# Rotations, gate products and down-bias rows of a fused attention and expert layer on another engine

### Which function is being tuned?

```python
Q, K, V = x @ Wq + bq, x @ Wk + bk, x @ Wv + bv
q_rot = concat([q_even * cos - q_odd * sin, q_even * sin - q_odd * cos])   # K the same
attn = softmax(where(causal, -inf, q_rot @ k_rot.T) / 8)
x = layernorm(x + (attn @ V) @ Wo + bo)
gate, up = min(g, 7), clip(u, -7, 7)                 # g, u: the halves of x @ W_gate_up[e] + bias
down = ((up + 1) * gate * sigmoid(1.702 * gate)) @ W_down[e] + down_bias[e]
x = layernorm(x + sum_e weight_e * down)
```

### Which lines change?

- Rotations 5 to 83 are issued by GpSimd; 0 to 4 stay on VectorE. The order within a slot is kept.
- EO becomes two buffers, so an evacuation waits for the rotation two before it.
- The gate's clamp and its two products go to GpSimd. The clamp now adds 1 as well, and the last step is a plain product. VectorE keeps the two evacuations G1 and U1.
- The down-bias loop of GpSimd, which ran in one piece ahead of the first loads of expert weights, is cut into 16 steps, one every 4 slots, behind those loads.
- MX is bf16 instead of f32. TABQ lies in a part of HB.

```diff
-    EO = sb("EO", [128, 1024], BF16)
+    EOS = [sb(f"EO{i}", [128, 1024], BF16) for i in range(2)]
-    MX = sb("MX", [128, 3 * 128], F32)
+    MX = sb("MX", [128, 3 * 128], BF16)
+    TABQ = HB[:, 3072:3840]
...
-        e.wait_ge(s_gu, 3 * x.i + 2)
-        e.tensor_scalar(U1, U1, -7.0, None, ALU.max).then_inc(s_gu, 1)
-
-    def dve_glu_tail(e, x):
+    def pool_glu(e, x):
+        e.wait_ge(s_gu, 2 * x.i + 2)
+        e.tensor_scalar(U1, U1, -7.0, 1.0, ALU.max, ALU.add).then_inc(s_up, 1)
         e.wait_ge(s_sg, 2 * x.i + 2)
         e.tensor_tensor(GL, SG[:, :], G1, ALU.mult).then_inc(s_gl, 1)
         e.wait_ge(s_gl, x.i + 1)
...
-        e.scalar_tensor_tensor(INTT[:, 256 * x.b:256 * (x.b + 1)], U1, 1.0, GL,
-                               ALU.add, ALU.mult).then_inc(s_int, 1)
+        e.wait_ge(s_up, x.i + 1)
+        e.tensor_tensor(INTT[:, 256 * x.b:256 * (x.b + 1)], U1, GL, ALU.mult).then_inc(s_int, 1)
...
@@ VectorE's program @@
-            for x in tail_at.get(k, ()):
-                dve_glu_tail(e, x)
...
             for x in rope_at.get(k, ()):
-                dve_rope(e, x)
+                if x.rope < 5:
+                    rotate(e, x)
...
@@ ScalarE's evacuation @@
-            if x.rope > 0:
-                e.wait_ge(s_rope, 3 * x.rope - 1)
+            if x.rope > 1:
+                e.wait_ge(s_rope, 3 * x.rope - 4)
...
@@ GpSimd's program @@
-        todo.setdefault(side + 6, []).append(("h1", 0))
+        for i in range(2 * NE):
+            todo.setdefault(side + 8 + 4 * i, []).append(("dnb", i))
...
         for k in range(len(od.slots)):
+            for x in rope_at.get(k, ()):
+                if x.rope >= 5:
+                    rotate(e, x)
+            for x in tail_at.get(k, ()):
+                pool_glu(e, x)
             for what, x in todo.get(k, ()):
...
+                elif what == "dnb":
+                    pool_dnb(e, x // 2, x % 2)
```

More of the change, by code:

```diff
@@ L301, in build_program @@
     TAB = [sb(f"TAB{i}", [128, 1536], BF16) for i in range(2)]
-    TABQ = sb("TABQ", [128, 768], BF16)
     P = [sb(f"P{i}", [128, 512], BF16) for i in range(3)]
-    EO = sb("EO", [128, 1024], BF16)
+    EOS = [sb(f"EO{i}", [128, 1024], BF16) for i in range(2)]
     T = sb("T", [128, 1024], BF16)
@@ L392, in build_program @@
     s_lse = sem("ln_sum")
-    s_lg = sem("ln_gate")
+    s_lg, s_up = sem("ln_gate"), sem("up_bounded")
     s_xb, s_dt, s_dm = sem("xbias"), sem("down_bias_part"), sem("down_bias")
@@ L420, in pe_bank @@
         elif y.kind == "G":
-            e.wait_ge(s_gu, 3 * y.i + 2)
+            e.wait_ge(s_gu, 2 * y.i + 2)
         elif y.kind == "D":
@@ L664, in dve_max, with rotate @@
             i.then_inc(s_m, 1)
-    def dve_rope(e, x):
+    def rotate(e, x):
         r = x.rope
@@ L687, in dve_rope @@
             e.wait_ge(s_rope, 3 * r)
-        even, odd = (EO[:, nq * i:nq * (i + 1)].unsqueeze(1).to_broadcast([128, 2, nq]) for i in range(2))
+        even, odd = (EOS[r % 2][:, nq * i:nq * (i + 1)].unsqueeze(1).to_broadcast([128, 2, nq]) for i in range(2))
         st2, t2 = (a[:, 0:2 * nq].rearrange("p (a c) -> p a c", a=2) for a in (st, T))
@@ L868, in act_unit @@
             e.wait_ge(s_u, x.u + 1)
-            if x.rope > 0:
-                e.wait_ge(s_rope, 3 * x.rope - 1)
+            if x.rope > 1:
+                e.wait_ge(s_rope, 3 * x.rope - 4)
             for half in range(2):
-                e.activation(EO[:, nq * half:nq * (half + 1)], aux[:, 512 * half:512 * half + nq], AF.Identity,
+                e.activation(EOS[x.rope % 2][:, nq * half:nq * (half + 1)], aux[:, 512 * half:512 * half + nq], AF.Identity,
                              bias=BKQ[:, col + half:col + half + 1]).then_inc(s_eo, 1)
@@ L964, in scalar_program @@
                 if part == 0:
-                    e.wait_ge(s_gu, 3 * x.i + 1)
+                    e.wait_ge(s_gu, 2 * x.i + 1)
                     if x.i > 0:
@@ L1027, in pool_piece, with pool_dnb @@
         e.dma_start(FW[:, 2048 * (pc % 4):2048 * (pc % 4 + 1)], src).then_inc(s_fw[pc % 4], 16)
+    def pool_dnb(e, ex, u):
+        row = XN[ex % 2]
+        a = ACC[:, 1024 * u:1024 * (u + 1)]
+        if ex + u == 0:
+            e.wait_ge(s_hb, 2)
+            e.wait_ge(s_cf, 5)
+        else:
+            e.wait_ge(s_dm, 2 * ex + u)
+        e.wait_ge(s_dnb[ex % 2], 16 * (ex // 2 + 1))
+        e.tensor_scalar(XN[2][:, :], row[:, :], COEF[:, 16 + 8 * u + ex:17 + 8 * u + ex], None,
+                        ALU.mult).then_inc(s_dt, 1)
+        e.wait_ge(s_dt, 2 * ex + u + 1)
+        e.tensor_tensor(a, XN[2][:, :], a, ALU.add).then_inc(s_dm, 1)
     def pool_program(e):
@@ L1081, in pool_program @@
                     e.dma_start(FW[:, :], io["wo"]).then_inc(s_wo, 16)
[L1082 to L1096, removed]
     def sp_x(e, n):
@@ L1167, in sync_program @@
         sp_x(e, 0)
-        e.dma_start(TABQ[:, :], io["tabq"][0]).then_inc(s_tabq, 16)
+        e.dma_start(TABQ, io["tabq"][0]).then_inc(s_tabq, 16)
         e.dma_start(MASKS, io["masks"]).then_inc(s_mk, 16)
@@ L1221, in sync_program @@
                     e.wait_ge(s_rope, 3 * od.find[("Q2", x - 1, 0, 0, 0)].rope + 2)
-                    e.dma_start(TABQ[:, :], io["tabq"][x]).then_inc(s_tabq, 16)
+                    e.dma_start(TABQ, io["tabq"][x]).then_inc(s_tabq, 16)
                 elif what == "xn":
```

### Where does the old version spend its time?

One profiled execution on the slowest core, in us unless ns is written; L12 is line 12 of the kernel. 1 busy time (PEld: TensorE's weight loads), 2 busy tenths in 40 slices (PEclk: granted clock), 3 DMA queues, 4 the chain that ended last, 5 costly groups with the idle time before them and its releaser, 6 DMA issues.

```text
span 3567.4 us, 62415 instructions; the slowest of 8 cores (3536.6 to 3567.4 us)
## 1 busy us (share of the span) xinstructions
PE 2697.4 (76%) x14400; PEld 1283.8 (36%) x14400; DVE 1964.2 (55%) x2429; ACT 1777.8 (50%) x3679; POOL 237.6 (7%) x209
## 2 busy tenths in 40 slices
PE   4257677785887877888888778888887777778885
PEld 2134344332343433433334333434343323333332
DVE  4223156564666645667666556566554666766722
ACT  1023322463555545655555556665565555555564
POOL 1000000072000000000000000000000011001001
PEclk8689899997999999999999999999998889989987
DMA  8655422323222223132222222222222121111112
GB/s 146 126 123 137 123 74 93 84 69 55 53 51 53 65 54 89 32 66 53 48 42 69 55 74 38 58 61 57 50 51 50 61 73 66 48 64 52 34 55 79
DMA packets 102555, 243.61 MB, mean 68 GB/s; under 512 B 13764, under 2 KB 63844, under 8 KB 95460
## 3 DMA queue, kind: packets, MB, share of 16 engines
q0 software_dynamic: 18864, 84.42, 14.7%
q1 hardware_dynamic: 83380, 155.19, 13.3%
HBM read 275.73 MB, written 48.38 MB: 91 GB/s over the span
## 4 chain that ended last, share of the span: by engine, by line
PE 56%; DVE 18%; issue 12%; ACT 5%; DMA 5%; POOL 2%; SPq 1%; DVEq 1%; ACTq 0%; POOLq 0%
PE CTX L599 11%; PE AUX L456 11%; PE S L580 10%; DVE MX L644 10%; PE AUX L533 8%; PE AUX L538 4%; PE AUX L551 3%; PE AUX L546 3%; ACT P L912 2%; PE AUX L557 2%; DVE CXB L703 2%; DMA KP<-ST 1%; ACT EO L872 1%; DMA q_d<-ST 1%; POOL XN L1093 1%
## 5 line engine op out<-in xcount | busy, mean ns | idle before, releaser
L644 DVE TENSOR_REDUCE MX<-AUX 128x2 f32<-128x1024 f32 (+3 forms) x1200 | 1338.1, 1137 | 712.6 <-PE AUX L456 524.7
L912 ACT ACTIVATE P<-S 128x512 bf16<-128x512 f32 (+9 forms) x2560 | 1259.2, 534 | 693.7 <-PE S L580 373.5
L599 PE MATMUL CTX<-P,VP 128*128 128x512 bf16 (+9 forms) x2560 | 918.6, 361 | 337.9 <-ACT P L912 174.7
L456 PE MATMUL AUX<-KP,QP 128*128 128x512 bf16 (+3 forms) x2400 | 727.9, 378 | 368.2 <-DVE MX L644 137.4
L580 PE MATMUL S<-QP,KP 128*128 128x512 bf16 (+9 forms) x2560 | 916.8, 362 | 3.7 <-issue 0.6
L599 PEld LDWEIGHTS CTX<-P,VP 128*128 128x128 bf16 x2560 | 254.2, 99 | 697.4 <-issue 519.2
L456 PEld LDWEIGHTS AUX<-KP,QP 128*128 128x128 bf16 x2400 | 190.1, 99 | 751.2 <-issue 706.8
L580 PEld LDWEIGHTS S<-QP,KP 128*128 128x128 bf16 x2560 | 253.7, 99 | 286.2 <-issue 70.0
L533 PE MATMUL AUX<-XT,WK 128*128 128x512 bf16 x768 | 198.9, 408 | 41.3 <-DMA XT<-x0T 37.2
L872 ACT ACTIVATE EO<-AUX,BKQ 128x512 bf16<-128x512 f32 (+1 forms) x168 | 104.7, 674 | 237.2 <-PE AUX L533 231.9
L538 PE MATMUL AUX<-WV,XT 128*128 128x256 bf16 x1536 | 193.2, 281 | 15.8 <-DVE MX L644 7.0
(11 more groups left out here) (93 smaller groups left out, 1778.8 us busy)
## 6 DMA issues: line engine op xcount, KB each, us to landing
XT<-xbf_d SPq DMA_DIRECT2D x44, 1024.0 KB, 5.3
FW<-gu POOLq DMA_DIRECT2D x64, 512.0 KB, 5.2
TAB<-tab SPq DMA_DIRECT2D x48, 384.0 KB, 6.2
FW<-dn POOLq DMA_DIRECT2D x32, 512.0 KB, 5.2
XN<-x SPq DMA_DIRECT2D x32, 512.0 KB, 4.4
out<-XN SPq DMA_DIRECT2D x32, 512.0 KB, 2.9
KP<-ST SPq DMA_DIRECT2D x192, 64.0 KB, 2.0
QP<-q_d SPq DMA_DIRECT2D x32, 260.0 KB
```

Of the source, the lines that this page charges most:

```text
L456: i = e.matmul(aux[:, 512 * hh:512 * hh + cols], qp[:, qbuf(s), h, 128 * qt:128 * (qt + 1)], kp[:, n % NSLOT, h, 0:cols], start=True, stop ...
L599: e.matmul(CTX[:, c0:nq], vp[:, n % NSLOT, kt % 4, VO[h]:VO[h] + 128], P[t % 3][:, c0:nq], start=first, stop=last).then_inc(s_pv, 1)
L644: e.tensor_reduce(mx[:, m, 2 * p:2 * p + 2, qt, c], aux[:, :].rearrange("p (b n) -> p b n", b=2)[:, :, 0:cols], axis=AX.X, op=ALU.max).the ...
L912: e.activation(P[t % 3][:, c0:nq], S2[t % 3][:, c0:nq], AF.Exp, scale=0.125).then_inc(s_exp, 1)
```

### How long did it take before?

| | |
|---|---|
| three runs | median 3629.66 us (3573.87 to 3736.3) |
| profiled execution | 3568.95 us, span 3567.4 us (slowest core) |
| TensorE busy | 2697.4 us (76%) |
| VectorE busy | 1964.2 us (55%) |
| ScalarE busy | 1777.8 us (50%) |
| GpSimd busy | 237.6 us (7%) |
| chain that ended last | TensorE 56%, VectorE 18%, issue 12%, ScalarE 5%, DMA 5%, GpSimd 2% |
| gate's clamp, first product, second product (L730, L734, L739) | 14.5, 26.9, 27.2 us, 64 of each |

### What happened to the run time?

Change in run time: -1.6%.

The changed kernel took 3513.28 us (median of 4 runs, 3510.04 to 3521.02), against 3571.54 and 3573.87 us for the kernel before: a ratio of 0.9837, 95% interval 0.9808 to 0.9865, or 58 us. (Every kernel here has some executions in which the clock of one die or both is lower and the time longer; the times and ratios from here on leave them out, so that one time is left of the kernel with the first 38 rotations back and two of the one with the down-bias loop cut alone.) The profiled execution took 3511.82 us.

What follows compares the result with a forecast made beforehand. The prediction took TensorE to set the pace through the long middle, stopped mostly by late results from VectorE's in-order queue. Its terms gave 3569 - 80 - 25 + 25 = about 3489 us; predicted 3490 us, range 3430 to 3560.

Steps and rivals of the forecast that it cites:

- What TensorE waits for VectorE shrinks by 80 us: Long middle of the span: TensorE's 293 us of waits for maxima reductions and context copies shrink, saving 80 us.
- somewhat over a quarter: Share by which TensorE's 293 us of waits for VectorE were assumed to shrink, giving 80 us.
- the forecast 230: Busy us taken from VectorE's 1964: some 160 from 79 rotations, some 69 from 64 gate units.
- VectorE's wait in front of a rotation delays TensorE: VectorE, in order, sits before a rotation until ScalarE evacuates the halves: most of 211.0 us idle at L691.
- The wait for expert weights goes, 25 us: TensorE's 27.8 us wait for the first expert weights, loaded behind GpSimd's down-bias loop, mostly goes: about 25 us.
- Slower rotations cost the side blocks 10 us: Side blocks: rotations of about 7.1 us instead of 2.1 delay the query's store, reload and maxima, adding 10 us.
- The pass of 128x1024, taken as 2.36 us: One GpSimd pass over 128x1024 took 2.36 us, so a rotation was forecast at about 7.1 us.
- the feared collapse at the dense stretch of nine chunks: Strongest contrary case: late rotations and queued gate products cost 175 us, 3665 us; slower by over 2% had 0.08.
- Stalls behind a busy GpSimd queue, 15 us: Work waiting behind GpSimd's busy queue was forecast to add 15 us.
- The relief: The 80 us forecast from TensorE waiting less for VectorE in the long middle of the span.

### Why was the prediction right in direction and range, and 23 us too low?

**The main cause.** The change took 58 us off (3571.5 to 3513.3 us). Four things that were measured apart make about 50 of them. VectorE's in-order queue got shorter by the rotations and the gate products, which took 53 us from the stretch between the first and the last down product (1722.3 us with both on VectorE, 1668.9 with both on GpSimd). The loads of the first expert weights no longer stood behind the down-bias loop in GpSimd's queue: 25.5 us when that loop alone was cut (143.7 to 118.2 us up to the first gate product). Against these, the side blocks became 19 us longer (675.7 to 694.9), and the first gate units lost some 9 us behind a full GpSimd queue. The other 8 us are small differences of the stages and between runs and were not traced.

The forecast gave 0.58 to a gain of over 2%. The gain was 1.63%, so the outcome that it held less likely (within 2%, 0.34) came.

**What TensorE waits for VectorE shrinks by 80 us: right in mechanism, too large.** In the traces the waits for the maxima banks and for the context copy fell from 293.3 to 234.8 us over the whole span, by 58.5. It was the largest error of the sum, 22 us; "somewhat over a quarter" was an assumption, and a fifth came. VectorE's busy time fell by 186 us instead of the forecast 230; 22 us of the difference are its own normalisation product, which got longer while GpSimd worked (last section).

In the stretch that gained 53 us these waits account for a part. The medians of the eight cores, with rotations and gate on VectorE and then both on GpSimd: waits for a maxima reduction 118.0 and 87.7 us, for the context copy 71.4 and 60.0, for probabilities 59.9 and 63.2. That is 38 us less. The rest is about TensorE's own work: the same matmuls kept it busy 1405 us and then 1389 (cores whose records are complete), with a mean granted clock of 0.97 and then 0.98, so nearly all of it at the upper of the clock's two levels (2.4 GHz). The clock was higher where TensorE waited less; whether the shorter waits raised it is not shown by any run. The forecast had no such term.

VectorE's busy time in that stretch fell by 112 us (1023 to 911), so about half a us came back for each us taken away, more for the gate products than for the rotations. The rest went into VectorE's idle time: it waited longer for TensorE.

**VectorE's wait in front of a rotation delays TensorE: not borne out.** With the rotations on VectorE but six slots behind their projection, its wait for the evacuated halves in that stretch fell from 62.8 us to nothing, and the stretch took 1709.6 us instead of 1698.0. Nothing of the wait came back as time. What the moved rotations brought is put down to their passes; that rests on this run, in which the later place cost something itself. The second buffer of halves, which shortens no pass, brought nothing that shows either (1722.3 us with it, 1724.7 without, rotations on VectorE).

**The wait for expert weights goes, 25 us: right.** 25.5 us with that part alone, and in the changed kernel that stage is as short (116.9 us).

**Slower rotations cost the side blocks 10 us: right place, half the size.** It was 19. The forecast named the query's own way through rotation, store and reload and gave no working for its 10 us. In the chain the query's rotation first stands behind the one of the last K, 6.5 us on GpSimd, and in the medians of the cores about 8 us of the delay lie in the transfers between store and reload. With the first 38 rotations back on VectorE and the others on GpSimd the stage fell to 676.5 us, and the profiled execution took 3489.75 us. The pass of 128x1024, taken as 2.36 us, was 2.1, so the forecast even had the rotation too slow. The side blocks paid all of it; the feared collapse at the dense stretch of nine chunks behind them did not come.

**Stalls behind a busy GpSimd queue, 15 us: right in kind, half the size.** The stretch from the first gate to the first down product grew by 7 us (159.5 to 166.4), 9 against the run with the gate back on VectorE. Two things in GpSimd's queue make the stall: the down-bias steps, cut into 16, most of which still run back to back, one every 5.6 us, and one rotation among them. The timeline of GpSimd in the changed kernel, that rotation and then the end of the steps up to the first gate product's end:

```profile
758.13 2.12 POOL L691 TENSOR_TENSOR ST<-EO,TAB 128x1024 bf16<-128x1024 bf16 x1
760.21 2.12 POOL L692 TENSOR_TENSOR T<-EO,TAB 128x1024 bf16<-128x1024 bf16 x1
762.47 2.12 POOL L694 TENSOR_TENSOR ST<-ST,T 128x1024 bf16<-128x1024 bf16 x1
...
844.49 2.84 POOL L1038 TENSOR_SCALAR XN<-XN,COEF 128x1024 f32<-128x1024 f32 x1 [0.23 <-POOL ACC L1041]
847.48 2.34 POOL L1041 TENSOR_TENSOR ACC<-XN,ACC 128x1024 f32<-128x1024 f32 x1
849.76 0.62 POOL L1026 DMA_DIRECT2D FW<-gu  x1
850.46 1.07 POOL L732 TENSOR_SCALAR FT<-FT 128x256 bf16<-128x256 bf16 x1
851.61 0.67 POOL L734 TENSOR_TENSOR FT<-SG,FT 128x256 bf16<-128x256 f32 x1
852.77 0.67 POOL L740 TENSOR_TENSOR HB<-FT 128x256 bf16<-128x256 bf16 x1 [0.49 <-POOL FT L734]
```

and the wait of VectorE that ends with it, with the wait of ScalarE for VectorE behind it:

```profile
DVE FT L727 <- POOL HB L740: 15.6, 1, 15.6
```

```profile
ACT SG L967 <- DVE FT L727: 18.7, 2, 15.9
```

The first gate unit was projected at 818 us, and its products ran at 850. The second unit's evacuation, queued on VectorE until 853.5, held ScalarE's next exponential of the gate, and with it the probabilities: one wait of 14.3 us on TensorE. With the gate on VectorE the longest such wait is 4.7 us, and the time from the first gate to the first down product is 157.3 us against 166.4. With the rotations on VectorE and the gate on GpSimd the stall did not come either: VectorE waited at most 2.1 us for the gate's last product, on any core, TensorE's longest wait for probabilities between 700 and 960 us was 2.0 us, and that stretch took 155.2. There no rotation stood among the steps, and the queue was drained 20 us after the first gate product began, not 31. So the stall needs the gate and the rotations both in GpSimd's queue.

**The sum.** Forecast: -80 - 25 + 10 + 15 = -80. Stages as measured: -57 - 27 + 19 + 7 + 2 = -56. The relief was 23 us smaller and the side blocks 9 us dearer than forecast, the stalls 8 us smaller. The last two cancel, which is luck; the size of the relief is the error that is left.

### What carries over to other kernels?

Work taken from an engine that is idle half the time is worth something only as far as its instructions stand ahead of what the bottleneck waits for; here it was about half of their duration (53 us for 112), and taking away the wait in front of the rotations alone brought nothing that shows (62.8 us of waiting gone, the stretch 1709.6 us instead of 1698.0). The receiving engine's queue is in order too: look in each stage for what now stands ahead of a latency-bound step, such as a rotation ahead of the query's store, or a bulk loop ahead of a gate product, and leave that stage's share where it was. Before crediting the headline move, run its by-product alone: here the order of a few loads made 25.5 of 58 us.

### What did the runs show of the hardware that was not expected?

A product on VectorE with both inputs in SBUF became longer while GpSimd worked. The normalisation of the context (L718), which reads two SBUF tensors, took 661 ns in the mean before and 817 in the changed kernel, 22 us in all; with the rotations back on VectorE it took 679, with only the gate back 802. The copy out of PSUM stayed at 656 ns and the maxima at 1137 against 1142. These mean times show that it goes with the rotations on GpSimd. How it may come about is seen in one case in the timelines of the changed kernel, GpSimd and then VectorE:

```profile
710.57 5.11 POOL L1014 TENSOR_TENSOR XN<-XN,BIASB 128x1024 f32<-128x1024 f32 x2 [8.26 <-DMA XN<-xq]
```

```profile
710.70 2.77 DVE L718 TENSOR_TENSOR CT<-CXB,REC 64x512 bf16<-64x512 f32 x1 [2.50 <-ACT REC L903]
```

VectorE's product, 0.69 us in the median, started 0.13 us after the first of two GpSimd passes of 2.4 us, and took 2.77: about the rest of that pass and then its own time. The Trainium skill says this in SBUF — State Buffer, section "Who interferes with whom": a VectorE instruction with two SBUF inputs contends with a GpSimd instruction that reads SBUF, the ports that they share are an exclusive lock, and the order of issue decides who is blocked; the trace agrees in this case, with 2.77 us against 0.69.

On GpSimd the clamp, with one input, took 1066 ns for 128x256, longer than a product of two inputs of that size (672), and bf16 saved little against f32 (2118 against 2374 ns for 128x1024). On VectorE the same bf16 pass takes 689 ns, and with the gate back there the same clamp took 247 and the second product 332. The Trainium skill, GPSIMD Engine Reference, section "4.1 Engine selection", calls two-input work about twice as slow on GpSimd and one-input work roughly at line rate; here it was 2.0 times for the second product (672 against 332 ns), 3.1 times for the bf16 pass of 128x1024 and 4.3 times for the clamp of two operations (1066 against 247 ns), and the measured figures decide.
